# Zero rows between the operand rows and the shift rows of the first attention's score matmuls: 48 rows made 33

## The chip, the cores and the metric

One core of one Trainium2 chip runs the whole program. The metric is the device time of one execution in microseconds (us), the median of several executions. Inputs and outputs are in HBM; everything is float32.

## What is computed

A chain of four residual blocks over x of shape (8, 512, 128), each followed by a layer norm:

```python
x = _layernorm(x + _L0_attn_ref(x, ...))   # selective scan block
x = _layernorm(x + _L0_ffn_ref(x, ...))    # 8 experts, the best one per token
x = _layernorm(x + _L1_attn_ref(x, w_Q, w_K, w_V))      # attention, 16 heads of 8
x = _layernorm(x + _L1_ffn_ref(x, ...))    # 6 nodes, each an attention with 8 heads of 16
```

The two attentions are ordinary softmax attentions over 512 tokens:

```python
scores = jnp.einsum('bhtd,bhsd->bhts', q, k) / sqrt(HD)
probs = jax.nn.softmax(scores, axis=-1)
attn = jnp.einsum('bhts,bhsd->bhtd', probs, v)
```

## The kernel before

The program runs in stages: the scan block (until about 340 us), together with the experts (until about 370 us), and then one long attention stage to the end. The attention stage is cut into units of 8 heads over 512 tokens. There are 64 of them: units 0 to 15 (kind `kc`) are the attention with heads of 8, two units per batch; units 16 to 63 (kind `kn`) are the six nodes with heads of 16, one per batch.

What a unit does, engine by engine:

- SyncE loads the unit's inputs, and `stack` copies the projected q and k, split in two parts of float32r each, into rows of the ring buffers `qst` and `kst` so that one matmul over the stacked rows adds up all products of parts. `kn` stacks 3 terms of 16 rows, 48 rows. `kc` stacks 4 terms of 8 rows, 32 rows. Heads of even number lie in partitions 0 and up, those of odd number in partitions 64 and up (`HALF`), so that two matmuls of different halves can run side by side in the array.
- TensorE computes the scores twice. `scores` (L1049) takes rows 0 to `RS` of the stack and writes one tile of 128 by 512 scores into `bank_s`; 32 such matmuls per unit. VectorE reduces each to its row maxima (L1503). The negated maxima are transposed (L1059), copied by ScalarE and put by `rows_m` into two more rows of `qst`, rows `RS` and `RS + 1`, which meet rows of ones in `kst`. `scoresT` (L1072) takes rows 0 to `RM = RS + 2`, and so yields transposed scores with the maximum already taken off; 32 such matmuls per unit.
- ScalarE takes the exponential of 1024 columns at a time (L838) into `PT`. `output` (L1089) multiplies it with the values, four heads side by side over 32 columns each. `turn` (L1103) transposes the result, VectorE divides it, and further matmuls (`value` L1035, `proj_kh` L1014, `proj_q` L1001, `proj_qh` L1022, `turn_ctx` L1113, `out_proj` L1123, `turn_x3` L1132) make up the rest of a unit.

The order of the work is written out by hand: in `body` of the tensor block each of the 16 steps of a unit issues one `scores`, one `scoresT` (two matmuls), a second `scores`, and then a part of `output` (eight matmuls), with the others at fixed steps. `scores` runs 36 tiles ahead of the rest (`LEAD`).

The row counts are set in the section on kinds (L246 to L256): `R` is the number of stacked rows, `RS` the rows of a score matmul, `RM` the rows with the two shift rows. For `kn`, `R` is 48, so `RS` is 48 and `RM` 50. For `kc`, `R` is 32, and `RS` and `RM` are raised to the same 48 and 50. So for `kc` 16 rows stand between the stack and the shift rows; POOL writes zeros there once, at the end of the stage before (L655 to L660): for each of the four places of the ring it fills `kst` with ones, then clears rows `R` to `RS` in both halves of `kst` and `qst`. The stack of `kn` later overwrites them.

```python
rows = slice(f * HALF, f * HALF + x.c.RS)
pe.matmul(bank_s[:, n % 2, :], qst[rows, x.r, h, t * P:(t + 1) * P], kst[rows, x.r, h, :], ...)   # L1049
rows = slice(f * HALF, f * HALF + x.c.RM)
mm = pe.matmul(sec(to, j), kst[rows, x.r, h, kc_ * P:(kc_ + 1) * P], qst[rows, x.r, h, :], ...)   # L1072
```

Of the kernel before, what the change touches and what calls it, by code (L numbers as in the profile page):

```python
# [5 lines left out]
F32 = mybir.dt.float32  # L6
# [45 lines left out]
def build(nc, a):  # L52
# [7 lines left out]
    with ExitStack() as ctx:  # L60
# [146 lines left out]
        S = {}  # L207
# [40 lines left out]
        kc, kn = Kind(), Kind()  # L248
        kc.node, kc.hd, kc.terms, kc.loads_qk, kc.loads_v = False, 8, TERMS_8, 1, 1
        kn.node, kn.hd, kn.terms, kn.loads_qk, kn.loads_v = True, 16, TERMS_16, 3, 2  # L250
        for c in (kc, kn):
            c.R = len(c.terms) * c.hd
            c.RS = max(c.R, 48)
            c.RM = c.RS + 2
            c.np_ = HU * c.hd
            c.scale = float(c.hd) ** -0.5  # L256

        def at_(c, q, r):

            x = Kind()  # L260
            x.q, x.r = q + r // RING, r % RING
            x.u = RING * x.q + x.r
            if isinstance(q, int):
                if not 0 <= x.u < U:
                    return None
                c = kc if x.u < UC else kn
            x.c, x.un = c, x.u - UC
            x.b = 2 * x.q + x.r // 2
            x.half = x.r % 2
            x.turn = x.q - QC * c.node  # L270
            return x
# [86 lines left out]
        def batch(b):  # L358

            return not isinstance(b, int) or 0 <= b < NB  # L360
# [226 lines left out]
        def _(pool):  # L587
# [18 lines left out]
            def rstd(mv_, t0, t1, eps, ready, link, done):  # L606

                pool.wait_ge(*ready)
                pool.tensor_tensor(t0, mv_[:, :, 1], eps, ALU.add).then_inc(link[0], 1)  # L609
                pool.wait_ge(*link)  # L610
                pool.tensor_tensor(t1, t0, half[:, :], ALU.pow).then_inc(done, 1)  # L611
# [10 lines left out]
            def split(x):  # L622

                if x is None:
                    return
                base = UC + 2 * x.un if x.c.node else x.u
                before_ = at_(x.c, x.q, x.r - 1)
                if before_ is not None:
                    need(pool, S[f"c_stk{before_.r}"], stacked(before_))
                need(pool, S["c_kf_ev"], x.u + 1)  # L630
                pool.sem_inc(passed, 1)
                in_parts(kf, kp_, base, S["c_sp"], 1 if x.c.node else 2)
                if x.c.node:
                    need(pool, S["c_qf_ev"], x.un + 1)
                    pool.sem_inc(passed, 1)
                    in_parts(qf, qp, base + 1, S["c_sp"], 1)
# [7 lines left out]
            def body(b):  # L644
                b2 = b - 2
                if batch(b2):
                    rstd(mvb, rsb0, rsb, eps_ln[:, :], (S["b_mv2"], b2 + 2), (S["b_rs2_link"], b2 + 2), S["b_rs2"])
                if batch(b):
                    rstd(mva, rsa0, rsa, eps_ln[:, :], (S["b_mv"], b + 2), (S["b_rs_link"], b + 2), S["b_rs"])
                if isinstance(b, int) and b == NB:  # L650

                    pool.wait_ge(S["b_y"], NB + 1)
                    pool.wait_ge(S["b_rs2"], NB)
                    for r in range(RING):
                        pool.memset(kst[:, r, :, :].bitcast(F32), 1.0).then_inc(S["c_ones"], 1)  # L655
                        pool.wait_ge(S["c_ones"], 5 * r + 1)
                        for f in range(2):
                            first = f * HALF + kc.R
                            for t in (kst, qst):
                                pool.memset(t[first:first + kc.RS - kc.R, r, :, :].bitcast(F32), 0.0).then_inc(S["c_ones"], 1)  # L660
                        pool.wait_ge(S["c_ones"], 5 * r + 5)
                    split(at_(kc, 0, 0))
            staged(pool, body, 3)

            split(at_(kc, 0, 1))
# [25 lines left out]
            def body(c, q, r):  # L691
                residual_rstd(at_(c, q, r - 1))
                final_sum(at_(c, q, r - 1))
                split(at_(c, q, r + 3))
                final_rstd(at_(c, q, r - 1))
            units(pool, body)
            end = at_(kn, QU - 1, RING - 1)
            final_sum(end)
# [987 lines left out]
```

## Time and profile before

| | |
|---|---|
| median of 3 runs | 2358.73 us (2356.44 to 2370.56) |
| the profiled execution, its own time | 2356.44 us |
| its span, first to last instruction | 2354.4 us |
| mean granted TensorE clock | 0.922 |
| TensorE matmuls busy | 2116.2 us, 90% |
| VectorE busy | 1742.3 us, 74% |
| ScalarE busy | 1476.5 us, 63% |
| GpSimd busy | 341.3 us, 14% |

The profiled execution took 2.0 us more than its span. A granted clock of 1.00 is 2.4 GHz and 0.50 is 1.2 GHz; a value between is a mean over time at the two. "48*128 48x512" at a matmul means 48 rows and 128 columns of weights, and 48 rows by 512 columns that stream past them.

### The profile page before, as it was taken

Reading aid. Unit: us, or ns where it says so; the run is one execution under the profiler, and the core shown is the slowest. Engines: PE = TensorE matmul, PEld = TensorE weight load, DVE = VectorE, ACT = ScalarE, POOL = GpSimd, SP = SyncE. Lnnn points to the kernel's source line nnn. Section 1 sums busy time; section 2 is a strip of 40 time slices with the busy share of each in tenths; the row PEclk is TensorE's granted clock in tenths of the full one; section 3 lists DMA queues with packets and bytes.
Section 4 is the critical chain, followed back from the end, with each engine's and each line's share of the span. In section 5 each row is a group of like instructions: output and inputs, shape, how many; then the busy total and the mean of one; then the engine's idle time right before and its main releaser. Section 6 shows DMA issues by size and latency. Waiting matters only on the chain.

```text
span 2354.4 us, 40695 instructions
## 1 busy us (share of the span) xinstructions
PE 2116.2 (90%) x11820; PEld 879.7 (37%) x11820; DVE 1742.3 (74%) x3501; ACT 1476.5 (63%) x2004; POOL 341.3 (14%) x385
## 2 busy tenths in 40 slices
PE   5758864999999999999999999999999999999995
PEld 2224431433434443343333334333333333333332
DVE  5847873677877777777677777677777677778884
ACT  4724540556656666777676767676767676776664
POOL 1101143000000011111011111010101111112223
PEclk9967885678998999999899999899999899999998
DMA  3010112322333345555465656555555555555521
GB/s 97 18 49 32 42 45 58 59 56 53 72 65 69 77 86 107 114 109 109 88 107 97 108 96 109 94 102 102 102 102 102 102 102 102 102 102 107 99 46 32
DMA packets 137173, 195.17 MB, mean 83 GB/s; under 512 B 20152, under 2 KB 55632, under 8 KB 137040
## 3 DMA queue, kind: packets, MB, share of 16 engines
q1 hardware_dynamic: 137040, 193.63, 42.6%
q8 instruction: 54, 0.88, 0.2%
q14 instruction: 79, 0.65, 0.1%
HBM read 75.45 MB, written 23.73 MB: 42 GB/s over the span
## 4 chain that ended last, share of the span: by engine, by line
PE 69%; DVE 15%; issue 8%; ACT 4%; POOL 2%; DMA 1%; DVEq 1%; SPq 0%; POOLq 0%; ACTq 0%
PE bank_s L1049 23%; PE bank_o L1089 19%; DVE big L1503 6%; PE bank_x L1072 5%; PE bank_m L1103 3%; PE bank_x L1035 3%; PE bank_x L1014 3%; ACT big L838 2%; PE bank_x L1001 2%; PE bank_m L1123 2%; PE bank_x L1022 2%; DVE big L1310 2%; PE bank_s L952 1%; DVE big L1301 1%; DVE big L1549 1%
## 5 line engine op out<-in xcount | busy, mean ns | idle before, releaser
L1503 DVE TENSOR_REDUCE big<-bank_s 128x1 f32<-128x512 f32 x2048 | 1338.2, 684 | 442.4 <-PE bank_s L1049 402.1
L838 ACT ACTIVATE big<-bank_x 128x1024 f32<-128x1024 f32 x1024 | 1046.1, 1022 | 477.8 <-PE bank_x L1072 469.5
L1049 PE MATMUL bank_s<-kst,qst 48*128 48x512 f32 x2048 | 864.4, 482 | 66.0 <-DVE big L1503 52.3
L1072 PE MATMUL bank_x<-qst,kst 50*128 50x512 f32 x2048 | 771.8, 458 | 5.1 <-ACT big L838 1.9
L1049 PEld LDWEIGHTS bank_s<-kst,qst 48*128 48x128 f32 x2048 | 365.4, 192 | 752.5 <-DVE big L1503 693.0
L1089 PE MATMUL bank_o<-big,at 128*32 128x512 f32 (+1 forms) x5104 | 598.6, 542 | 3.4 <-ACT big L838 2.0
L1072 PEld LDWEIGHTS bank_x<-qst,kst 50*128 50x128 f32 x2048 | 312.4, 191 | 29.2 <-ACT big L838 22.4
L618 POOL CAST at<-at 128x512 fp32r<-128x512 f32 x112 | 68.2, 609 | 1375.9 <-ACT at L769 1086.8
L1089 PEld LDWEIGHTS bank_o<-big,at 128*32 128x32 f32 x5104 | 103.5, 110 | 182.1 <-issue 164.1
L620 POOL TENSOR_TENSOR at<-at 128x512 fp32r<-128x512 f32 x112 | 143.1, 1277 | 10.1 <-POOL at L618 0.3
L806 ACT ACTIVATE at<-bank_o 128x512 f32<-128x512 f32 x128 | 76.3, 596 | 66.6 <-PE bank_o L1089 66.6
L1310 DVE TENSOR_SCALAR big<-big 128x128 f32<-128x128 f32 x192 | 62.4, 397 | 41.7 <-POOL big L611 40.7
L1103 PE MATMUL bank_m<-ident,at 128*128 128x128 f32 x512 | 87.3, 295 | 1.0 <-ACT at L806 0.7
L846 ACT ACTIVATE big<-bank_x,big 128x128 f32<-128x128 f32 x256 | 68.7, 376 | 26.2 <-DVE big L1449 14.6
L609 POOL TENSOR_TENSOR big<-big,eps_ln 128x4 f32<-128x4 f32 x40 | 13.7, 344 | 470.5 <-DVE big L1305 470.5
L1149 PE MATMUL bank_x<-xw,big 128*128 128x512 f32 x128 | 77.5, 751 | 0.0
L1103 PEld LDWEIGHTS bank_m<-ident,at 128*128 128x128 f32 x512 | 55.6, 144 | 51.6 <-issue 49.3
L1493 DVE TENSOR_REDUCE big<-big 128x128 f32<-128x1024 f32 x32 | 60.9, 1904 | 5.9 <-ACT big L846 5.9
L1035 PE MATMUL bank_x<-at 128*128 128x128 f32 x384 | 60.4, 304 | 0.0
L1035 PEld LDWEIGHTS bank_x<-at 128*128 128x128 f32 x384 | 50.8, 206 | 19.8 <-issue 19.8
L1022 PE MATMUL bank_x<-at 128*128 128x512 f32 x96 | 53.9, 643 | 3.2
L1123 PE MATMUL bank_m<-big,at 128*128 128x512 f32 x96 | 54.9, 655 | 0.7 <-issue 0.7
(151 smaller groups left out, 1499.0 us busy)
## 6 DMA issues: line engine op xcount, KB each, us to landing
at<-nodes_d SPq DMA_DIRECT2D x144, 256.0 KB, 5.2
kst<-at SPq DMA_DIRECT2D x288, 128.0 KB
qst<-at SPq DMA_DIRECT2D x288, 128.0 KB
nodes_d<-big SPq DMA_DIRECT2D x48, 256.0 KB, 2.9
at<-w_d SPq DMA_DIRECT2D x48, 193.0 KB, 5.3
at<-x2T_d SPq DMA_DIRECT2D x32, 256.0 KB, 3.8
kst<-at SPq DMA_DIRECT2D x128, 64.0 KB
qst<-at SPq DMA_DIRECT2D x128, 64.0 KB
```

The lines of the kernel that those rows point to most:

```text
L620: pool.tensor_tensor(dst[:, 1, :], src, dst[:, 0, :], ALU.subtract).then_inc(done, n)
L838: act.activation(PT[:, kp, h, :, :], ring.take()[0].rearrange("p (c n) -> p c n", c=2), ACT.Exp, scale=x.c.scale).then_inc(S["c_ex"], 1)
L1022: pe.matmul(to[:, 0:L], st_qk[x.half][:, P:2 * P], q_sb[x.r], start=True, stop=True).then_inc(S["c_qh_ps"], 1)
L1035: mm = pe.matmul(to[:, k * n:(k + 1) * n], t[:, P + k * P:P + (k + 1) * P], w, start=True, stop=True)
L1049: pe.matmul(bank_s[:, n % 2, :], qst[rows, x.r, h, t * P:(t + 1) * P], kst[rows, x.r, h, :], start=True, stop=True).then_inc(S["c_s_ps"], 1)
L1072: mm = pe.matmul(sec(to, j), kst[rows, x.r, h, kc_ * P:(kc_ + 1) * P], qst[rows, x.r, h, :], start=True, stop=True)
L1089: mm = pe.matmul(bank_o[COL * h:COL * (h + 1), cols], vaug[x.half][:, 2 * kp + j, GH * k + h, :], PT[:, kp, h, j, cols], start=(kp == 0 an ...
L1103: mm = pe.transpose(bank_m[:, t * P:(t + 1) * P], ot_sb[:, t * P:(t + 1) * P], ident[:, :])
L1123: pe.matmul(bank_m[:, :], st_o[x.half][:, 0:P], ctxT, start=True, stop=True).then_inc(S["c_wo_ps"], 1)
L1149: mm = pe.matmul(sec(bank_x[:, t % 2, :], j), hT[:, t * P:(t + 1) * P], xw[:, j * 512:(j + 1) * 512], start=True, stop=True)
L1310: i = dve.tensor_scalar(dst[:, t * D:(t + 1) * D], src[:, t * D:(t + 1) * D], mv_[:, t, 0:1], rs_[:, t:t + 1], ALU.subtract, ALU.mult)
L1503: dve.tensor_reduce(nm[:, k, at_n:at_n + 1], bank_s[:, n % 2, :], AX.X, ALU.max, negate=True).then_inc(S["c_red"], 1)
```

## The change

`RS` of a kind is now at least 33 and no longer at least 48. That alters nothing for `kn`. For `kc`, `RS` is 33 and `RM` is 35: a score matmul of units 0 to 15 takes 33 rows where it took 48, the transposed one 35 where it took 50, and the shift rows are rows 33 and 34 of each half, no longer 48 and 49. One zero row is left between stack and shift rows. POOL's clearing is now written as one row at `first` for each half; the zero rows are one and no longer sixteen.

```diff
         for c in (kc, kn):
             c.R = len(c.terms) * c.hd
-            c.RS = max(c.R, 48)
+            c.RS = max(c.R, 33)
             c.RM = c.RS + 2
...
                             for t in (kst, qst):
-                                pool.memset(t[first:first + kc.RS - kc.R, r, :, :].bitcast(F32), 0.0).then_inc(S["c_ones"], 1)
+                                pool.memset(t[first:first + 1, r, :, :].bitcast(F32), 0.0).then_inc(S["c_ones"], 1)
```

The number and the order of instructions are the same on every engine, and so are their semaphore waits. No column count changes, and the products that are left out were products of zeros.

## Rows read from the trace of the kernel before

**Rows 1.** The page: shares of the span, busy tenths in 40 slices, the chain
```profile
span 2354.4 us, 40695 instructions
...
PE 2116.2 (90%) x11820; PEld 879.7 (37%) x11820; DVE 1742.3 (74%) x3501; ACT 1476.5 (63%) x2004; POOL 341.3 (14%) x385
...
PE   5758864999999999999999999999999999999995
...
PEclk9967885678998999999899999899999899999998
...
PE 69%; DVE 15%; issue 8%; ACT 4%; POOL 2%; DMA 1%; DVEq 1%; SPq 0%; POOLq 0%; ACTq 0%
```

**Rows 2.** Busy time in stretches: units 0 to 15, then the rest
```profile
core 0: us, PE busy (x) PEld busy (x) DVE busy (x) ACT busy (x) POOL busy (x), PEclk, DMA share, GB/s
419.60:911.00 491.40, 470.84 (x3396) 200.06 (x3396) 371.13 (x730) 303.82 (x363) 41.79 (x50) 0.90 0.35 72
911.00:2354.40 1443.40, 1367.69 (x7578) 545.82 (x7577) 1095.74 (x2135) 993.65 (x1200) 220.48 (x241) 0.97 0.54 97
```

**Rows 3.** L1072 alone (matmuls; weight loads; PEclk) in stretches of one clock each
```profile
419.60:447.70 28.10, 14.61 (x24) 5.97 (x24) 0.50 0.37 58
447.70:505.70 58.00, 24.07 (x66) 9.72 (x66) 1.00 0.29 61
505.70:533.00 27.30, 13.39 (x22) 5.48 (x22) 0.50 0.35 88
...
812.90:826.50 13.60, 6.09 (x10) 2.49 (x10) 0.50 0.23 39
826.50:911.00 84.50, 33.52 (x92) 13.55 (x92) 1.00 0.50 102
...
sum 491.40, PE 204.99 PEld 83.13; mean PE 17.08 PEld 6.93
```

**Rows 4.** Busy time of all engines in three stretches of units 0 to 15
```profile
506.00:533.00 27.00, 27.00 (x145) 10.27 (x145) 15.57 (x31) 12.22 (x14) 0.00 (x0) 0.50 0.34 87
600.00:627.00 27.00, 26.18 (x212) 11.64 (x211) 23.06 (x49) 18.24 (x22) 3.09 (x4) 1.00 0.34 61
388.00:413.00 25.00, 20.83 (x31) 8.46 (x31) 19.04 (x32) 0.27 (x1) 1.87 (x2) 0.50 0.26 76
```

**Rows 5.** TensorE's groups by shape from 506 to 533 us
```profile
L1049 PE MATMUL bank_s<-kst,qst 48*128 48x512 f32 x22 | 13.6, 717 | 1.4 <-DVE big L1503 1.4
L1072 PE MATMUL bank_x<-qst,kst 50*128 50x512 f32 x22 | 13.4, 708 | 0.0
L1089 PE MATMUL bank_o<-big,at 128*32 128x256 f32 x88 | 11.8, 629 | 0.0
```

**Rows 6.** Expert stage: TensorE's timeline, and two stretches of all engines
```profile
246.01 5.40 PE L1149 MATMUL bank_x<-xw,big 128*128 128x512 f32 x8
...
246.30:249.60 3.30, 3.30 (x5) 1.25 (x5) 3.23 (x8) 0.66 (x6) 0.00 (x0) 0.50 0.03 10
249.70:253.10 3.40, 3.16 (x17) 1.75 (x17) 3.07 (x9) 3.05 (x12) 0.00 (x0) 1.00 0.00 0
```

**Rows 7.** L1072 alone in stretches of units 16 and later
```profile
928.90:1144.00 215.10, 87.39 (x240) 35.33 (x240) 1.00 0.55 103
1144.00:1157.60 13.60, 4.87 (x8) 1.99 (x8) 0.50 0.65 89
```

**Rows 8.** Groups by shape: weight loads of 50 and of 128 rows, then POOL's clears
```profile
L1072 PEld LDWEIGHTS bank_x<-qst,kst 50*128 50x128 f32 x2048 | 312.4, 191 | 29.2 <-ACT big L838 22.4 <-issue 6.1 <-ACT big L830 0.5
...
L1123 PEld LDWEIGHTS bank_m<-big,at 128*128 128x128 f32 x96 | 14.5, 190 | 18.1 <-ACT big L814 9.8 <-issue 8.3
...
L660 POOL MEMSET qst<- 16x2048 f32 x8 | 14.5, 1816 | 0.0
L660 POOL MEMSET kst<- 16x2048 f32 x8 | 14.4, 1802 | 0.4
L655 POOL MEMSET kst<- 128x2048 f32 x4 | 7.2, 1808 | 0.3
```

## The prediction

> **What bounds the kernel now.** I read the page first. TensorE is busy for 90% of the span and carries 69% of the chain that ended last; VectorE follows with 74% and 15% [rows 1]. The line PEclk, in tenths of full speed, is not all nines: it dips in slices 5 to 9 and again, mildly, at 11 and from 13 on [rows 1]. So the second view is busy time in stretches, with its column PEclk. The change touches only units 0 to 15, which run from 419.6 to 911.0 us. There TensorE is busy 470.84 of 491.40 us and VectorE 371.13, and the mean granted clock is 0.90; in the rest of the program it is 0.97 [rows 2]. TensorE bounds these units, and its clock is what could be better or worse in them.
>
> The third view cuts these 491.4 us where the granted clock changes, and counts in each piece the matmuls of L1072, 32 per unit, as a measure of progress [rows 3]. After a start at 0.50 (28.1 us, 24 matmuls) there are six pieces at 1.00, the first and last of which are shown: together 395.0 us and 436 matmuls, 0.906 us each. Between them lie five at 0.50 (27.3, 10.3, 3.4, 13.7 and 13.6 us, the first and last shown): together 68.3 us and 54 matmuls, 1.265 us each. Units that are processed at 1.2 GHz thus cost 40.5 us, at 2.4 GHz 29.0 us.
>
> **What the clock goes by.** That is the question on which this forecast hangs, since the change alters no instruction but the rows that the matmuls span. The rows give three observations.
>
> First, being busy does not bring the clock back. From 506 to 533 us TensorE is busy 27.00 of 27.00 us and the clock stays at 0.50 throughout [rows 4]. What ran there was score matmuls over 48 and 50 rows and output matmuls over 32 weight columns [rows 5]. From 388 to 413 us, the run-in with score matmuls of 48 rows alone, busy 20.83 of 25.00 us, it is 0.50 as well [rows 4].
>
> Second, matmuls that fill the array do bring it back quickly. In the expert stage eight of 128 rows and 128 weight columns run for 5.40 us; the clock is 0.50 in their first part and 1.00 from 249.7 us on [rows 6]. TensorE was fully busy in both places; the matmuls differ in how much of the array they fill.
>
> Third, with 48 and 50 rows the clock does come back in units 0 to 15, but late: after 3.4 to 27.3 us [rows 3].
>
> From this I conclude that a matmul counts for the clock by the part of the array it fills, rows included, and that units 0 to 15 at 48 rows only just regain full speed. In the stretch at 506 us, rows times weight columns times streamed columns, in millions: L1049 22 x 48 x 128 x 512 = 69.2, L1072 22 x 50 x 128 x 512 = 72.1, L1089 88 x 128 x 32 x 256 = 92.3 [rows 5]. With 33 and 35 rows the first two fall to 47.6 and 50.5. The three together go from 233.6 to 190.4, 18% less in the same time. A mixture that needed up to 27.3 us to regain the clock is made 18% thinner, and I expect that it does not regain it at all before the units of the nodes, whose 48 rows stay.
>
> The Trainium skill has a rule that speaks otherwise: "TensorE: Matmul & The Clock Gate", Part 1, says that the clock is set by how busy the engine has been recently. By that rule nothing would change here and the time would be that of before. This trace does not agree with it in its plain form: 27.00 us of 27.00 busy at a clock of 0.50 [rows 4]. It is a rival below.
>
> **The change part by part.** The sum is made against the profiled execution's own 2356.4 us, 2.3 us under the median of the runs shown, and 2.0 us over its span.
>
> - Matmuls of 33 and 35 rows, by themselves: 0 us. The columns that stream, 512, are the same. The trace has no matmul of 33 rows; the nearest rows are weight loads: 191 ns over 50 rows and 190 ns over 128 [rows 8]. A loss or gain of 1% in 1024 matmuls of L1049 and L1072 at some 0.45 us, two side by side, would be 2 us either way.
> - The clock in units 0 to 15. It stands at 0.50 when the stage begins [rows 3], so nothing has to fall first. If it stays there, the 436 matmuls of L1072 that ran at 1.00 take 1.265 us each and not 0.906: 436 x 0.359 = +156.5 us. Nothing hides this: TensorE is the engine that the others wait for here. At 2.4 GHz TensorE idles 0.82 us of 27 [rows 4], and at half clock VectorE drops to 15.57 of 27.00 busy, so it is not late next. The low bound for 1.265 us is the first piece, 28.1 / 24 = 1.17: +115 us; the high one the last short piece, 13.6 / 10 = 1.36: +198 us. I take 1.265, the mean over all five after the start.
> - The clock when the node units begin: their matmuls keep 48 and 50 rows, and before they regained the clock after 3.4 to 13.6 us. Such a stretch costs 13.6 us for 8 matmuls of L1072, where 215.1 / 240 = 0.896 us each would be 7.2: +6.4 us [rows 7]. Bounds 0 and 20 us, for none or three such stretches; I take one.
> - POOL's clears: 0 us. They lie on the path ahead of the stage (POOL is 2% of the chain [rows 1]), but a clear of 16 rows takes 1.80 to 1.82 us and a fill of 128 rows 1.81 [rows 8], so one of a single row should take that too. The lower bound, if it were free in proportion, is a rival below.
> - The shift rows go to other partitions, with as many DMAs of the same size: 0 us.
>
> Sum: 2356.4 + 156.5 + 6.4 = 2519.3 us, slower by 6.9%.
>
> **Rivals.**
>
> A. The clock comes back now and then. Steps with the value and key projections put in matmuls of 128 rows, and these may lift it at times, as they may have done before. For it: the pieces at 0.50 were of very different length, 3.4 to 27.3 us [rows 3], so chance has a part. Against it: the clock came back five times in 68.3 us, each time with the thicker mixture. If half of the 436 matmuls ran at full clock, the cost is 78 us and the time 2435 + 6 = some 2440 us.
>
> B. The rows are not counted, either because the clock goes by busy time or by columns, or because the array is taken in blocks of rows, in which 33 and 48 are the same. For it: the contrast of rows 4 and rows 6 could come from the 32 weight columns of L1089 alone; the run-in with scores alone was also idle 4.2 of 25 us. No row has scores of another row count under otherwise equal work. Then nothing changes: 2356 us, within 1%.
>
> C. The other side: POOL's clears get shorter. Place: the 16 clears of L660 that stand one after another ahead of the first split and the first stack. Together they take 14.5 + 14.4 = 28.9 us [rows 8]; at 1/16 of their rows and time proportional, 27 us go, all of it on the path: 2356 - 27 = 2329 us. It decides only if the time of a clear depends on its rows and the clock rule of B holds; the 128-row fill at 1808 ns against 1802 ns for 16 rows speaks plainly against it.
>
> **How the numbers follow.** A measurement of this kernel can tell about 1% from no change. The forecast, the clock at 0.50 through units 0 to 15: 0.62, with its own range from 2356 + 115 to 2356 + 198, trimmed to 2475 to 2550. Rival A: 0.15, between 2385 and 2475. Rival B: 0.19. Rival C: 0.04. Slower by over 1% is the forecast and A: 0.77. Within 1% is B: 0.19. Faster by over 1% is C: 0.04. The predicted time is that of the forecast, 2519 us. Without B and C the range would leave out 0.23, more than two in ten, so it reaches down to B: 2350 to 2550.
>
> **What would show each step.** Right: the granted clock from 419 us to the end of unit 15 is at or near 0.50 (0.90 before), TensorE is busy nearly all of that stretch, L1072 needs 1.2 to 1.3 us a matmul in it, and the stage ends some 155 us later than at 911 us; after that the pieces look as before, at 0.97. The POOL clears still take 1.8 us each and begin and end at the same times. Wrong in the clock step: a PEclk near 0.90 between 419 and 911 us. In between, rival A: a few pieces at 1.00, and a number of matmuls in them that gives the time by the two prices above. If the clock is low and the time is still near 2356 us, the prices are wrong, since then TensorE was not what bounded these units.

## The result, and the profile after

The changed kernel takes 2473.48 us (median of four runs, 2472.39 to 2484.70). Its ratio to the kernel before is 1.0467, with an interval of 1.0395 to 1.0539. Its profiled execution took 2464.4 us with a span of 2462.4, which is 108.0 us more than the span before. A ratio leaves out runs that lie over 1.5% above the fastest of the same kernel, among them a fourth one of the kernel before, of 4257.24 us, and with 40 rows, further below, the profiled execution itself.

The page of the changed kernel, with the rows that answer to [rows 1]; the last two are groups of its part 5, with busy time and mean ns of one:

```profile
span 2462.4 us, 40695 instructions
...
PE 2231.1 (91%) x11820; PEld 911.2 (37%) x11820; DVE 1743.6 (71%) x3501; ACT 1479.0 (60%) x2004; POOL 341.3 (14%) x385
...
PEclk9968875575755777999989999989999999999997
...
PE 72%; DVE 14%; issue 7%; ACT 4%; POOL 2%; DVEq 0%; DMA 0%; SPq 0%; POOLq 0%; ACTq 0%
...
L1049 PE MATMUL bank_s<-kst,qst 48*128 48x512 f32 (+1 forms) x2048 | 908.4, 510 | 58.5 <-DVE big L1503 47.0
L1072 PE MATMUL bank_x<-qst,kst 50*128 50x512 f32 (+1 forms) x2048 | 829.5, 489 | 5.4 <-ACT big L838 2.2
```

VectorE, ScalarE and GpSimd are as busy in microseconds as before. Only TensorE's busy time grew noticeably, by 115 us, and the line PEclk shows where: slices 7 to 16 stand at 5 to 7, where before they climbed from 5 to 9.

Busy time in stretches, the changed kernel: units 0 to 15, then the rest; columns as in [rows 2]:

```profile
421.20:1014.20 593.00, 578.06 (x3398) 228.87 (x3398) 372.17 (x730) 306.13 (x363) 41.78 (x50) 0.66 0.28 59
1014.20:2462.40 1448.20, 1375.15 (x7578) 548.39 (x7577) 1096.11 (x2135) 993.72 (x1200) 220.45 (x241) 0.96 0.53 97
```

Units 0 to 15 take 593.0 us where they took 491.4 [rows 2]: 101.6 of the 108.0 us. Their granted clock is 0.66 and was 0.90. Ahead of them lie 1.6 us more, behind them 4.8.

L1072 alone, in stretches of one clock each, the changed kernel; it answers to [rows 3]. A change from 0.50 to 1.00 is called a return below, and the five returns before the last, at 955.1, are those in the middle:

```profile
421.20:490.90 69.70, 34.07 (x56) 13.92 (x56) 0.50 0.29 51
490.90:521.60 30.70, 12.40 (x34) 5.01 (x34) 1.00 0.24 54
521.60:644.50 122.90, 56.56 (x94) 23.33 (x94) 0.50 0.23 53
644.50:678.60 34.10, 13.47 (x38) 5.30 (x36) 1.00 0.28 54
678.60:757.10 78.50, 35.32 (x59) 14.45 (x59) 0.50 0.24 50
757.10:764.00 6.90, 2.43 (x7) 1.13 (x8) 0.99 0.13 36
764.00:798.10 34.10, 15.36 (x26) 5.99 (x25) 0.50 0.28 64
798.10:832.20 34.10, 13.82 (x38) 5.59 (x38) 1.00 0.28 53
832.20:869.80 37.60, 17.03 (x28) 6.95 (x28) 0.50 0.26 60
869.80:900.50 30.70, 12.38 (x34) 5.00 (x34) 1.00 0.34 69
900.50:955.10 54.60, 23.24 (x39) 9.56 (x39) 0.50 0.22 53
955.10:1014.20 59.10, 23.26 (x65) 9.37 (x65) 1.00 0.55 105
```

Two things are to be seen here. At full clock a matmul of L1072 costs what it cost: 195.6 us for 216 of them, 0.906 us each, the same figure as before. So 33 and 35 rows make nothing slower by themselves. And half clock is the common state: 397.4 us for 302 matmuls, 1.316 us each; of these, the stretches after the first take 327.7 us for 246, 1.332 each. The number at full clock fell from 436 to 216. (A matmul that lies across a border is counted on both sides: the pieces add up to 518 now and to 514 before, for 512 matmuls.)

The same kind of matmul stands ahead of all five returns in the middle. TensorE's timeline of the changed kernel around the one at 644.5 us:

```profile
639.74 0.79 PE L1049 MATMUL bank_s<-kst,qst 33*128 33x512 f32 x1
639.74 1.22 PE L1072 MATMUL bank_x<-qst,kst 35*128 35x512 f32 x2
640.33 0.63 PE L1049 MATMUL bank_s<-kst,qst 33*128 33x512 f32 x1
640.89 1.08 PE L1089 MATMUL bank_o<-big,at 128*32 128x256 f32 x8
641.90 2.08 PE L1014 MATMUL bank_x<-at,wc 128*128 128x512 f32 x2
643.90 0.75 PE L1049 MATMUL bank_s<-kst,qst 33*128 33x512 f32 x1
643.91 0.75 PE L1072 MATMUL bank_x<-qst,kst 35*128 35x512 f32 x1
644.49 0.39 PE L1049 MATMUL bank_s<-kst,qst 33*128 33x512 f32 x1
644.50 0.39 PE L1072 MATMUL bank_x<-qst,kst 35*128 35x512 f32 x1
```

L1014, the projection with 128 rows and 128 weight columns, ran for 2.08 us at half clock; less than 1 us after it the matmuls are at full speed (0.39 us where 0.63 stood). All five returns, at 490.9, 644.5, 757.1, 798.1 and 869.8 us, came within 4.2 us of the start of a projection of L1014, and the sixth, at 955.1, 2.1 us after the start of one of L1022. Before the change five of the six came without any projection. TensorE's timeline of the kernel before around the return at 584.2 us:

```profile
581.81 0.79 PE L1049 MATMUL bank_s<-kst,qst 48*128 48x512 f32 x1
581.81 1.22 PE L1072 MATMUL bank_x<-qst,kst 50*128 50x512 f32 x2
582.41 0.62 PE L1049 MATMUL bank_s<-kst,qst 48*128 48x512 f32 x1
582.96 0.40 PE L1059 MATMUL bank_m<-ident,big 128*32 128x128 f32 x1
583.29 1.05 PE L1089 MATMUL bank_o<-big,at 128*32 128x256 f32 x8
584.27 0.49 PE L1049 MATMUL bank_s<-kst,qst 48*128 48x512 f32 x1
```

In the last 4 us before these five returns ran score and output matmuls and at most one transpose of the maxima (L1059). Ahead of four of the five, four transposes of 128 rows (L1103 or L1132, 1.1 us together) had started 5.1 to 5.8 us earlier. They did not bring the clock back by themselves: in the changed kernel some 95 matmuls of these two lines ran at half clock in units 0 to 15, and none stands in the 7 us ahead of a return.

The clears of POOL, groups by shape from 330 to 375 us of the changed kernel:

```profile
L660 POOL MEMSET qst<- 1x2048 f32 x8 | 14.5, 1816 | 0.0
L660 POOL MEMSET kst<- 1x2048 f32 x8 | 14.4, 1801 | 0.4
```

One row takes as long as 16 did [rows 8].

### The profile page after: what moved, and what is told of

It reads as the page before. It is cut to its first block, busy times and chain, and to the rows that moved or that the text cites. A ratio compares the mean times of both kernels' runs of the same rounds, so it can differ in the third digit from the quotient of the medians.

```text
span 2462.4 us, 40695 instructions
## 1 busy us (share of the span) xinstructions
PE 2231.1 (91%) x11820; PEld 911.2 (37%) x11820; DVE 1743.6 (71%) x3501; ACT 1479.0 (60%) x2004; POOL 341.3 (14%) x385
## 4 chain that ended last, share of the span: by engine, by line
PE 72%; DVE 14%; issue 7%; ACT 4%; POOL 2%; DVEq 0%; DMA 0%; SPq 0%; POOLq 0%; ACTq 0%
PE bank_s L1049 24%; PE bank_o L1089 21%; PE bank_x L1072 6%; DVE big L1503 5%; PE bank_m L1103 3%; PE bank_x L1035 3%; PE bank_x L1014 3%; ACT big L838 2%; PE bank_x L1001 2%; PE bank_m L1123 2%; PE bank_x L1022 2%; DVE big L1310 2%; PE bank_s L952 1%; DVE big L1549 1%; PE bank_m L1059 1%
## 5 line engine op out<-in xcount | busy, mean ns | idle before, releaser
L1049 PE MATMUL bank_s<-kst,qst 48*128 48x512 f32 (+1 forms) x2048 | 908.4, 510 | 58.5 <-DVE big L1503 47.0
L1072 PE MATMUL bank_x<-qst,kst 50*128 50x512 f32 (+1 forms) x2048 | 829.5, 489 | 5.4 <-ACT big L838 2.2
L1049 PEld LDWEIGHTS bank_s<-kst,qst 48*128 48x128 f32 (+1 forms) x2048 | 385.0, 206 | 771.4 <-DVE big L1503 698.3
L1089 PE MATMUL bank_o<-big,at 128*32 128x512 f32 (+1 forms) x5104 | 650.1, 587 | 2.8 <-ACT big L838 2.0
L1072 PEld LDWEIGHTS bank_x<-qst,kst 50*128 50x128 f32 (+1 forms) x2048 | 336.2, 205 | 30.3 <-ACT big L838 21.8
L1089 PEld LDWEIGHTS bank_o<-big,at 128*32 128x32 f32 x5104 | 107.9, 115 | 217.7 <-issue 200.8
L1103 PE MATMUL bank_m<-ident,at 128*128 128x128 f32 x512 | 94.2, 312 | 0.7 <-ACT at L806 0.7
L1103 PEld LDWEIGHTS bank_m<-ident,at 128*128 128x128 f32 x512 | 60.1, 153 | 57.7 <-issue 54.6
L1035 PE MATMUL bank_x<-at 128*128 128x128 f32 x384 | 61.9, 310 | 0.0
L1035 PEld LDWEIGHTS bank_x<-at 128*128 128x128 f32 x384 | 52.1, 211 | 19.8 <-issue 19.8
L788 ACT ACTIVATE at<-bank_x 128x512 f32<-128x512 f32 (+1 forms) x63 | 34.4, 547 | 39.3 <-PE bank_x L1035 37.3
L1022 PE MATMUL bank_x<-at 128*128 128x512 f32 x96 | 54.8, 653 | 3.2
```

What stands on the lines that cost most here:

```text
L1022: pe.matmul(to[:, 0:L], st_qk[x.half][:, P:2 * P], q_sb[x.r], start=True, stop=True).then_inc(S["c_qh_ps"], 1)
L1035: mm = pe.matmul(to[:, k * n:(k + 1) * n], t[:, P + k * P:P + (k + 1) * P], w, start=True, stop=True)
L1089: mm = pe.matmul(bank_o[COL * h:COL * (h + 1), cols], vaug[x.half][:, 2 * kp + j, GH * k + h, :], PT[:, kp, h, j, cols], start=(kp == 0 an ...
L1103: mm = pe.transpose(bank_m[:, t * P:(t + 1) * P], ot_sb[:, t * P:(t + 1) * P], ident[:, :])
```

## The experiments

The theory after the result: the clock goes by how much of the array the matmuls span, rows included, whatever the rows hold. The rivals: rows are taken in blocks of 32 and another part of the change (the clears, the contents or the place of the shift rows) costs the time; and, for the returns, chance. All edits below are to the kernel before, and in all of them POOL clears one row of `kst` and 32 rows of `qst` per half:

```diff
-                            for t in (kst, qst):
-                                pool.memset(t[first:first + kc.RS - kc.R, r, :, :].bitcast(F32), 0.0).then_inc(S["c_ones"], 1)
+                            pool.memset(kst[first:first + 1, r, :, :].bitcast(F32), 0.0).then_inc(S["c_ones"], 1)
+                            pool.memset(qst[first:first + 32, r, :, :].bitcast(F32), 0.0).then_inc(S["c_ones"], 1)
```

**48 rows, with the zeros in `qst` alone.** The edit is the one above; `RS` is 48 for both kinds.

> Units 0 to 15 at 48 and 50 rows as before, but the filling rows are zero in qst alone (POOL clears one row of kst and 32 rows of qst), so that 15 of them multiply zeros by ones. Theory (the clock goes by how many array rows and columns the matmuls span, whatever is in them): the time of before, ratio 0.995 to 1.005, granted clock from 420 to 911 us near 0.90. Rival (the loss of 4.7% came from the clears or from what lies in the rows, not from their number): the clears are again new here, so a ratio clearly above 1, up to 1.047.

Measured: 1.0006, interval 0.9968 to 1.0044. The granted clock of units 0 to 15 is 0.89, and they take 497.4 us. So other clears, and unused rows that multiply zeros by ones and no longer by zeros, cost nothing that can be told from noise. This run is the base of the next ones.

**40 rows.**

```diff
-            c.RS = max(c.R, 48)
+            c.RS = max(c.R, 48 if c.node else 40)
```

> Units 0 to 15 at 40 and 42 rows, zeros as in the run with 48. Theory (rows counted one by one): between the two kernels, ratio 1.015 to 1.045, granted clock of units 0 to 15 between 0.90 and the 0.67 of the changed kernel, with more than the five recoveries in the middle of them or longer pieces at full clock. Rival (rows are taken in blocks of 32 and another part of the change costs the time): ratio 1.00 or 1.047, like one end and not between.

Measured: 1.0332, interval 1.0243 to 1.0421. The mean lies between 48 and 33 rows as the theory has it, but the runs spread from 2424 to 2476 us, more than those with 33 rows, and the interval overlaps that of 33 rows. The higher clock and the further returns that were expected were not seen: the profiled execution has 0.65 in these units, no better than with 33 rows, and five returns in the middle. Being the longest run, the one outside the ratio, it speaks neither way. Over the whole span the other three had a granted clock of 0.863, 0.881 and 0.868, the six of the changed kernel 0.848 to 0.865. So this version speaks against "like 48 rows" and does not separate 40 from 33 by itself.

**62 rows in units 0 to 15** (`48 if c.node else 62`).

> Units 0 to 15 at 62 and 64 rows, 30 of them zero; node units stay at 48 and 50. Theory: the clock in units 0 to 15 rises sooner, in unit 0 as well, and each piece at 0.50 is 3.4 us long; of the 96 us that these units spend at 0.50 some 60 go, each worth 0.28 us: ratio 0.990 to 0.996. Rival (blocks of 32 rows: 48 and 62 fill the same two blocks): ratio 1.000.

Measured: 0.9916, interval 0.9883 to 0.9949.

**62 rows in all units** (`max(c.R, 62)`).

> All 64 units at 62 and 64 rows. Theory: as in the run before, and the pieces at 0.50 among the node units (10 of them, 3.4 to 13.6 us, some 68 us in all, each us worth about 0.47) become shorter or vanish: 17 to 32 us more, ratio 0.975 to 0.990. Rival (blocks of 32): ratio 1.000, granted clock of the node units 0.97 as before.

Measured: 0.9866, interval 0.9805 to 0.9926, 2336.07 us. Busy time in stretches, units 0 to 15 and the rest, with 62 rows in units 0 to 15 alone:

```profile
420.40:895.10 474.70, 452.11 (x3398) 193.93 (x3398) 371.13 (x730) 303.76 (x363) 41.84 (x50) 0.96 0.36 74
895.10:2344.30 1449.20, 1373.03 (x7578) 548.21 (x7577) 1096.69 (x2135) 993.65 (x1200) 220.44 (x241) 0.97 0.53 97
```

and with 62 rows in all units:

```profile
419.90:893.10 473.20, 449.99 (x3397) 193.81 (x3398) 371.18 (x730) 304.05 (x363) 41.87 (x50) 0.96 0.36 74
893.10:2333.50 1440.40, 1364.33 (x7578) 546.30 (x7577) 1095.88 (x2135) 994.93 (x1200) 220.86 (x241) 0.97 0.54 97
```

Nothing was added but rows that yield zeros, and units 0 to 15 take 474.7 and 473.2 us where they took 491.4 [rows 2], at a clock of 0.96; their time at half clock fell from 96 us to 38 and 34. That refutes blocks of 32 rows, since 48 and 62 would fill the same two, and the base with the same clears lies clearly apart (1.0006, interval from 0.9968). Blocks smaller than that are not refuted. The second part of the expectation missed. The node units take 1440.4 us where they took 1443.4, not 17 to 32 us less, and their clock reads 0.97 both times. The failed step is that their pieces at half clock would vanish: from unit 16 to the end of the program 77 us at half clock are left, where the kernel before has 87 and the one with 62 rows in units 0 to 15 alone some 100. Why more rows remove so little of it there is not shown. Both intervals lie below 1, so both versions are faster than the kernel before, by about 1%, and faster than the changed one; between themselves they overlap.

**50 rows for L1072 alone.** `RS` is 33 for `kc`, and the shift rows stay at 33 and 34; the added rows are zero in `qst`:

```diff
-                rows = slice(f * HALF, f * HALF + x.c.RM)
+                rows = slice(f * HALF, f * HALF + 50)
```

> The changed kernel, but the transposed score matmuls of units 0 to 15 (L1072) take 50 rows again; the shift rows stay at rows 33 and 34, the rows above them are zero in qst. L1049 stays at 33 rows. Theory (rows count, each matmul by its own): the score matmuls span 83 rows in pairs, where the kernel before has 98, the changed one 68 and the run with 40 rows 82, so the time is close to that of the run with 40: ratio 1.015 to 1.045, below the changed kernel's 1.047. Rival (the place of the shift rows or the clears cost the time): ratio 1.047 still.

Measured: 1.0325, interval 1.0235 to 1.0416, the ratio of the run with 40 rows. Two different ways to about the same sum of rows give the same time, and the shift rows lay where the changed kernel has them. The runs spread again, from 2429 to 2464 us. The profiled execution, at the upper end, has units 0 to 15 at 586.3 us and a clock of 0.67, against 593.0 us and 0.66 in the changed kernel. The means favour the theory, but the interval reaches to 1.0416 and that of the changed kernel starts at 1.0395. This is the only version in which row count and place of the shift rows move apart, so the rival that the place costs the time is made unlikely and not excluded.

**The projection twice.** The changed kernel's row counts, and the matmul of `proj_kh` doubled for `kc`:

```diff
+                if not x.c.node:
+                    pe.matmul(to, w, src, start=True, stop=True)
                 pe.matmul(to, w, src, start=True, stop=True).then_inc(S["c_kh_ps"], 1)
```

> The changed kernel with the projection of units 0 to 15 (L1014 after the change, 128 rows and 128 weight columns) issued twice into the same place; the second gives the same result. In the changed kernel each of the five recoveries in the middle of units 0 to 15 came within 4.2 us of this projection, and six such projections at half clock brought none. Theory: with twice as much of it the clock comes back at nearly every unit; granted clock of units 0 to 15 0.75 to 0.90 instead of 0.63 for 420 to 957 us. Price of the work added: 16 times 1.1 to 2.0 us; gain from the clock 35 to 80 us; ratio 1.01 to 1.04. Rival (the recoveries come by chance): clock about 0.63, ratio 1.055 to 1.062, 1.047 plus the work added.

Measured: 1.0332, interval 1.0268 to 1.0396. It does more work than the changed kernel and is not slower; its profiled span is 2450.5 us against 2462.4. TensorE's timeline at 625 us of this run (L1014 has become L1015 and L1016, and the line numbers behind it are higher by two):

```profile
625.37 2.08 PE L1015 MATMUL bank_x<-at,wc 128*128 128x512 f32 x2
627.24 1.85 PE L1016 MATMUL bank_x<-at,wc 128*128 128x512 f32 x2
629.02 0.50 PE L1051 MATMUL bank_s<-kst,qst 33*128 33x512 f32 x1
629.02 0.49 PE L1074 MATMUL bank_x<-qst,kst 35*128 35x512 f32 x1
629.36 0.39 PE L1051 MATMUL bank_s<-kst,qst 33*128 33x512 f32 x1
```

Ten projections for units 0 to 15 met half clock in this run from 415 us on, and each of the ten was followed by a return within 4.8 us. In the changed kernel ten did too, and five were. (The expectation speaks of six that brought none; it is five: at 416.0, 445.6, 558.1, 599.3 and 711.6 us.) The clock of 420 to 957 us rose from 0.63 to 0.73. That is under the 0.75 to 0.90 that was expected, since the clock fell again within 3 to 34 us after nine of the ten returns. Ten of ten against five of ten speaks clearly against chance as what brings them; what decides whether a single projection does is not shown.

**No zero row at all.** `48 if c.node else 32`, and the one row of `kst` is filled with ones, as it is now a shift row.

> Units 0 to 15 with no zero row at all: L1049 takes 32 rows, L1072 34. Theory: 66 rows in a pair of matmuls where the changed kernel has 68, so the clock is as in the changed kernel, 0.60 to 0.68 over units 0 to 15, ratio 1.045 to 1.06. Rival (a matmul of 32 rows takes another partition of the array than one of 34, and the two kinds no longer run side by side or wait for each other at each change): start to start of a pair grows over 0.33 us at full clock, ratio above 1.07.

Measured: 1.2057, interval 1.1985 to 1.2129. Here the expectation missed and its rival was right. TensorE's timeline of this run:

```profile
702.94 0.79 PE L1049 MATMUL bank_s<-kst,qst 32*128 32x512 f32 x1
703.66 1.22 PE L1072 MATMUL bank_x<-qst,kst 34*128 34x512 f32 x2
704.81 0.79 PE L1049 MATMUL bank_s<-kst,qst 32*128 32x512 f32 x1
705.53 1.08 PE L1089 MATMUL bank_o<-big,at 128*32 128x256 f32 x8
```

In the changed kernel L1049 and L1072 start within 0.01 us of each other, as at 643.90 us above. Here L1072 starts 0.72 us after L1049, and the next L1049 after both. The same two pairs thus span 2.59 us at half clock (702.94 to 705.53) where they spanned 1.15 (639.74 to 640.89). The matmul of 32 rows and the one of 34 do not run side by side. At the end of these units, when L1049 already works on 48 rows for the nodes, it and L1072 with its 34 rows start together again; it is the 32 rows beside the 34 that keep them apart:

```profile
1388.19 0.50 PE L1049 MATMUL bank_s<-kst,qst 48*128 48x512 f32 x1
1388.19 0.50 PE L1072 MATMUL bank_x<-qst,kst 34*128 34x512 f32 x1
```

TensorE stays at half clock for nearly all of these units, which fits the theory, as less of the array is in use per microsecond. First all of TensorE's work in them, then L1014 alone from unit 2 to unit 15:

```profile
420.50:1415.00 994.50, 994.30 (x3396) 376.91 (x3395) 389.88 (x729) 311.78 (x363) 41.54 (x50) 0.52 0.17 35
414.00:1260.00 846.00, 29.06 (x28) 7.03 (x28) 0.50 0.15 31
```

TensorE is busy 994.30 of 994.50 us and the clock is 0.52: the plainest case that being busy does not raise it. This run is also the forecast's clock, half speed without a return until unit 15. And it limits what the doubled projection showed: 14 single projections (x28, two matmuls each) ran here at half clock, and none brought a return, where five of ten did in the changed kernel. What runs beside a projection counts too.

## Why the prediction was right, and where it was not

**What bounds the units, and where the time would come from: right.** 101.6 of 108.0 us lie in units 0 to 15, with the clock down from 0.90 to 0.66 and TensorE busy 578 of 593 us.

**That rows count for the clock: right.** The series bears it out: 33 rows 1.0467, 40 rows 1.0332, 48 rows 1.0006, 62 rows 0.9916. By the rule of the Trainium skill that the forecast weighed ("TensorE: Matmul & The Clock Gate", Part 1: how busy the engine has been), nothing would have changed; the trace disagrees with it in that form (994.30 of 994.50 us busy at a clock of 0.52). That the rows are counted in steps finer than 32 rests on 48 against 62 rows; 33 against 40 is within the intervals.

**That the clock does not come back in units 0 to 15: wrong.** This step carried the central figure. It came back five times in the middle, and 216 matmuls of L1072 ran at full clock where the forecast had none. What I had written off as rival A, that the value and key projections lift it, is what happened, though with the key projection (L1014) alone, as no value matmul ran in the 7 us ahead of these returns. It fits nearly to the count: A supposed half of 436. The doubled projection shows that it brings returns, though not alone, as the version without a zero row has it. The error was to treat a unit as one mixture. The 18% that I took off were an average over score and output matmuls between two projections, and the projection itself had not become thinner. In one part the step held: between projections the thinner mixture did not bring the clock back once, where the thicker one had done so five times.

**The price of a matmul at half clock: too low.** I took 1.265 - 0.906 = 0.359 us; measured is 1.332 - 0.906 = 0.426. The short pieces of before held no matmul of L1014 and none of the value matmuls (L1035), while the long ones after the first hold 16.4 and 15.8 us of them, some 0.13 us for each L1072. The short ones held more transposes for each L1072 instead, which works the other way; the difference measured is 0.067 us. The two errors partly cancel. With the mean over all pieces, 1.316, the 220 matmuls that went over are 90 us; the 78 that had been at half clock already cost 6 us more (96.4 us before, 78 x 1.316 = 102.6 now); the four more that are counted twice are 5 us. Together that is the 101.6 measured, to within rounding. At the forecast's own price rival A came out at some 2440 us; the profiled execution took 2464.

**The clears, the shift rows, the row count by itself: 0 us each, right.** A clear of one row takes 1.80 us as one of 16 did; 0.906 us per L1072 at full clock both times; 1.0006 for other clears.

**Behind unit 15: 4.8 us where 6.4 was written, but not shown to have that cause.** From unit 16 on, time at half clock grew from 87 to 104 us, but with 62 rows in units 0 to 15 alone it was some 100 us and the node units took 1449.2 us, without a change to them.

The range held the time only because it was wide enough to take in rival A. The forecast's own range, 2475 to 2550 us, did not hold the profiled 2464.4, nor the median of 2473.48.

## What to carry to other kernels

When a TensorE-bound stage shows a mean granted clock below 1, cut it where the clock changes and look at which matmuls ran just before each return. If they use few rows, rows of zeros that fill the tile (here up to 62 and 64 of a half) leave the streamed columns as they are and can pay: 1.3% here, with an interval of 0.7 to 2.0. Price the two speeds from long pieces, and look for dense matmuls that come once per round before saying that the clock will stay down.

## What the runs showed of the hardware that was not expected

- Rows of zeros count for the clock like others, whether they meet zeros or ones (1.0006), and they do not count in blocks of 32 (48 to 62 rows: 491.4 to 474.7 us). How fine the steps are is not shown.
- One zero row decides whether two matmuls run side by side: at half clock a pair with 33 and 35 rows starts within 0.01 us, with 32 and 34 the second starts 0.72 us later, and the kernel takes 1.2057 of the time before.
- A dense projection can bring the clock back, or not: five of ten with 33 rows around it, ten of ten when doubled, none of 14 with matmuls of 32 and 34 rows around it.
- More work can be no slower: the projection doubled gives 1.0332 where the same kernel without it has 1.0467; the intervals, up to 1.0396 and from 1.0395, just touch.
- Open: whether the 32 weight columns of L1089 count as a quarter, as the forecast had it; no run changed them.
